# A rank-16 adapter term as a matmul of 16 rows or of all 128 rows

### What is the reference?

```python
def qat_lora_linear(x, W, b, A, B):          # A: 16 x in, B: out x 16
    Wq = fake_quant_weight(W)                # 8 bits, per tensor
    base = jnp.einsum('bsi,oi->bso', x, Wq) + b
    lora = jnp.einsum('bsr,or->bso', jnp.einsum('bsi,ri->bsr', x, A), B)
    return base + 2.0 * lora
...
x = _layernorm(x + attention(x))             # x: 8 x 2048 x 1024, causal, 16 heads
h = qat_lora_linear(x, W_fc, b_fc, A_fc, B_fc)        # 1024 -> 4096
h = jax.nn.gelu(h)
x = _layernorm(x + qat_lora_linear(h, W_proj, b_proj, A_proj, B_proj))   # 4096 -> 1024
```

### Which lines change?

From the second chunk on, the adapter's matmul takes all 128 rows: the whole packed tile of B's blocks, and as its other operand a buffer `UZ[r]` (one for each of the four row groups) that is zero outside rows 32r to 32r + 31. The four buffers are cleared by VectorE in the first chunk and filled from `UO`; for the later token blocks `factor` writes its four row groups into them, each in an instruction of its own. The first chunk keeps the matmul of 16 rows. `UO` is now one buffer instead of four.

```diff
--- before.py
+++ after.py
@@ -172,8 +172,9 @@
     UPt = at("UPt", [128, TC], BF16, 172032)
     PTMP = [at("PTMP%d" % i, [128, TC], F32, 172544 + 1024 * i) for i in range(2)]
     TSQ = [at("TSQ%d" % i, [128, TC], BF16, 174592 + 512 * i) for i in range(2)]
-    UO = [at("UO%d" % i, [128, 512], BF16, o) for i, o in
-          enumerate([175616, 182784, 183808, 184832])]
+    UO = at("UO", [128, 512], BF16, 175616)
+
+    UZ = [at("UZ%d" % r, [128, 512], BF16, 185856 + 1024 * r) for r in range(4)]
     HH = at("HH", [128, 32 * TC], BF16, 193024)
     OST = [at("OST%d" % i, [128, TC], F32, 176640 + 1024 * i) for i in range(4)]
     MB2 = at("MB2", [128, TC], F32, 180736)
@@ -256,6 +257,7 @@
     d_ad = sem("d_ad")
     s_um = sem("s_um")
     s_uo = sem("s_uo")
+    s_uz = sem("s_uz")
     s_fc = sem("s_fc")
     s_gelu = sem("s_gelu")
     s_upm = sem("s_upm")
@@ -637,7 +639,7 @@
             if t == 0:
                 e.wait_ge(s_q2, oc + 1)
             if oc == 0:
-                e.wait_ge(s_uo, t // 2 + 1)
+                e.wait_ge(s_uo, 5 + 4 * (t // 2) if t else 1)
                 e.wait_ge(s_xt, 8 * (t // 2) + 8)
                 if t:
                     e.wait_ge(s_upt, t)
@@ -651,9 +653,13 @@
                 e.matmul(BK[oc % 4][:, 0:TC], RTF[:, 1024 * oc + 128 * i:1024 * oc + 128 * i + 128],
                          XT16[:, 2048 * i + TC * t:2048 * i + TC * t + TC],
                          start=(i == 0), stop=False)
-            q, r = oc // 4, slice(32 * (oc % 4), 32 * (oc % 4) + 16)
-            e.matmul(BK[oc % 4][:, 0:TC], BSF[r, 128 * q:128 * q + 128],
-                     UO[t // 2][r, TC * (t % 2):TC * (t % 2) + TC], start=False, stop=True).then_inc(s_fc, 1)
+            q, r, o = oc // 4, oc % 4, TC * (t % 2)
+            if t:
+                lhs, rhs = BSF[:, 128 * q:128 * q + 128], UZ[r][:, o:o + TC]
+            else:
+                rows = slice(32 * r, 32 * r + 16)
+                lhs, rhs = BSF[rows, 128 * q:128 * q + 128], UO[rows, o:o + TC]
+            e.matmul(BK[oc % 4][:, 0:TC], lhs, rhs, start=False, stop=True).then_inc(s_fc, 1)
 
         DNB = [BK[4], BK[5], BK[1]]
 
@@ -921,10 +927,17 @@
             e.scalar_tensor_tensor(RSC[:, :], BK[bank + 1][:, 0:512], 1e-5, RSC[:, :], ALU.add,
                                    ALU.subtract).then_inc(s_l1, 1)
 
+
         def factor(nb):
             e.wait_ge(s_um, nb + 1)
-            e.tensor_scalar(UO[nb][:, :], BK[4 if nb == 0 else 3][:, 0:512], SML[:, 1:2],
-                            None, ALU.mult).then_inc(s_uo, 1)
+            if nb == 0:
+                e.tensor_scalar(UO[:, :], BK[4][:, 0:512], SML[:, 1:2], None,
+                                ALU.mult).then_inc(s_uo, 1)
+            else:
+                for r in range(4):
+                    rows = slice(32 * r, 32 * r + 32)
+                    e.tensor_scalar(UZ[r][rows, :], BK[3][rows, 0:512], SML[rows, 1:2], None,
+                                    ALU.mult).then_inc(s_uo, 1)
 
         e.wait_ge(d_w["tri"], 16)
         for j, (kind, g, _) in enumerate(ITEMS):
@@ -1021,6 +1034,13 @@
                 e.tensor_add(y2(t, dc), PTMP[n % 2][:, 0:TC], y2(t, dc)).then_inc(s_y2, 1)
                 if dc == 3 and t in (1, 3, 5):
                     factor((t + 1) // 2)
+                if dc == 5 and t == 0:
+                    for r in range(4):
+                        e.memset(UZ[r][:, :], 0.0).then_inc(s_uz, 1)
+                    e.wait_ge(s_uz, 4)
+                    for r in range(4):
+                        rows = slice(32 * r, 32 * r + 32)
+                        e.tensor_copy(UZ[r][rows, :], UO[rows, :]).then_inc(s_uo, 1)
             e.wait_ge(s_stm, 8 * t + 8)
             e.tensor_copy(MB2[:, :], BK[6][:, 0:TC]).then_inc(s_l2, 1)
             e.wait_ge(s_l2, 3 * t + 1)
```

### What did one profiled run look like?

How to read it: one execution, slowest core, us unless ns; L and a number is a source line. 1 busy time by engine, 2 the same in 40 slices (tenths; PEclk the granted TensorE clock), 3 DMA queues, 4 the chain that set the end, 5 groups by cost and what they waited for, 6 DMA issues and landing times.

```text
span 1164.9 us, 23529 instructions; the slowest of 8 cores (1162.0 to 1164.9 us)
## 1 busy us (share of the span) xinstructions
PE 1038.2 (89%) x8242; PEld 647.2 (56%) x8242; DVE 544.0 (47%) x1074; ACT 658.5 (57%) x982; POOL 75.9 (7%) x129
## 2 busy tenths in 40 slices
PE   4698888888888888997797999999999999999994
PEld 1232444443443444443366778687786877868674
DVE  2158787877887856689876201202011120111202
ACT  1145898898888988788541432524335253352532
POOL 5000011111111003201000000000000000000000
PEclk9899999999999999999899999999999999999997
DMA  9930343444554235767476000101001010010101
GB/s 118 164 105 19 109 122 110 134 121 119 161 143 121 83 127 165 178 201 235 130 229 221 22 16 1 37 2 37 2 1 37 2 37 1 1 37 1 37 1 37
DMA packets 42288, 99.78 MB, mean 86 GB/s; under 512 B 5824, under 2 KB 20288, under 8 KB 42176
## 3 DMA queue, kind: packets, MB, share of 16 engines
q0 software_dynamic: 22352, 53.68, 19.2%
q1 hardware_dynamic: 19824, 44.60, 12.2%
HBM read 98.98 MB, written 8.39 MB: 92 GB/s over the span
## 4 chain that ended last, share of the span: by engine, by line
PE 62%; ACT 13%; DVE 11%; issue 8%; DMA 5%; POOL 1%; ACTq 0%; DVEq 0%; SPq 0%; POOLq 0%
PE PSD L651 19%; PE PS L671 14%; ACT PT L748 9%; PE PSD L506 7%; PE PSD L671 5%; PE PSD L655 4%; DMA RDm<-ropeD 4%; DVE QK L936 2%; PE BIG L534 2%; PE BIG L538 2%; PE PSD L608 2%; ACT RD L717 2%; DMA STG<-wPRr 1%; PE PSD L517 1%; DVE MXW L879 1%
## 5 line engine op out<-in xcount | busy, mean ns | idle before, releaser
L748 ACT ACTIVATE PT<-PSD 128x1024 bf16<-128x1024 f32 (+1 forms) x320 | 277.0, 898 | 31.6 <-PE PSD L506 20.8
L651 PE MATMUL PSD<-XA,RTF 128*128 128x256 bf16 x2048 | 270.7, 276 | 6.4 <-ACT HH L797 5.4
L506 PE MATMUL PSD<-QK 96*64 96x512 bf16 (+7 forms) x1280 | 179.5, 355 | 58.1 <-ACT PT L748 29.4
L797 ACT ACTIVATE HH<-PSD,BFCS,SML 128x256 bf16<-128x256 f32 x256 | 141.9, 564 | 131.9 <-PE PSD L655 131.8
L651 PEld LDWEIGHTS PSD<-XA,RTF 128*128 128x128 bf16 x2048 | 181.8, 98 | 55.1 <-issue 8.5
L671 PE MATMUL PS<-HH,RTP 128*128 128x256 bf16 x1536 | 176.9, 274 | 0.0
L671 PEld LDWEIGHTS PS<-HH,RTP 128*128 128x128 bf16 x1536 | 149.3, 98 | 20.5 <-issue 1.7
L506 PEld LDWEIGHTS PSD<-QK 96*64 96x64 bf16 (+1 forms) x1280 | 59.7, 108 | 162.0 <-issue 155.9
L956 DVE TENSOR_SCALAR PT<-PT 128x1024 bf16<-128x1024 bf16 (+3 forms) x288 | 108.0, 382 | 54.6 <-ACT PT L748 53.6
L1021 DVE TENSOR_TENSOR XA<-PTMP,XA 128x256 bf16<-128x256 f32 x64 | 27.2, 425 | 184.4 <-ACT PTMP L806 184.3
L806 ACT ACTIVATE PTMP<-PS,BPRS,SML 128x256 f32<-128x256 f32 x48 | 27.0, 562 | 126.6 <-PE PS L676 126.6
(11 more groups left out here) (190 smaller groups left out, 1110.7 us busy)
## 6 DMA issues: line engine op xcount, KB each, us to landing
STG<-wFCr POOLq DMA_DIRECT2D x32, 512.0 KB, 3.9
STG<-wPRr POOLq DMA_DIRECT2D x32, 512.0 KB, 4.0
STG<-wPRr SPq DMA_DIRECT2D x32, 512.0 KB, 4.4
STG<-wFCr SPq DMA_DIRECT2D x20, 512.0 KB, 4.6
XR<-xT POOLq DMA_DIRECT2D x32, 256.0 KB, 3.9
out<-OST SPq DMA_DIRECT2D x64, 128.0 KB, 1.8
QX<-wFCr SPq DMA_DIRECT2D x12, 512.0 KB, 5.6
XA<-xT POOLq DMA_DIRECT2D x3, 1024.0 KB, 33.2
```

What stands on the lines that cost most here:

```text
L506: mm = e.matmul(PSD[slot][64 * hf:64 * hf + 64, 512 * i:512 * i + ext], KH[c % 2][i][0:rows, 128 * kt + 64 * hf:128 * kt + 64 * hf + 64], ...
L651: e.matmul(BK[oc % 4][:, 0:TC], RTF[:, 1024 * oc + 128 * i:1024 * oc + 128 * i + 128], XT16[:, 2048 * i + TC * t:2048 * i + TC * t + TC], ...
L748: e.activation(heads2(PTB[a % NPT], 0, ext), heads2(PSD[j % 2], 0, ext), AF.Exp, scale=ISQ).then_inc(s_exp, 1)
L797: e.activation(HH[:, TC * oc:TC * oc + TC], BK[oc % 4][:, 0:TC], AF.Gelu, bias=BFCS[:, oc:oc + 1], scale=SML[:, 2:3]).then_inc(s_gelu, 1)
```

### What were the times without the change?

| | |
|---|---|
| median of 3 runs | 1170.11 us (1168.2 to 1261.88) |
| profiled execution, its time | 1166.4 us |
| its span, slowest core | 1164.9 us (cores 1162.0 to 1164.9) |
| busy share of the span | TensorE 89%, weight loads 56%, ScalarE 57%, VectorE 47%, GpSimd 7% |
| chain that ended last, by line | L651 (up-projection) 19%, L671 (down-projection) 14% + 5%, L655 (adapter of the up-projection) 5% |
| granted TensorE clock, mean of a core | 0.973 to 0.977 |
| granted clock in the stretch 720 to 1140 us | 1.00 in each of seven windows of 60 us |

### What was predicted before the run?

The prediction took the feed-forward from the second chunk on to be bound by TensorE. 47 us saved less 5 us given back made 42 us, thus about 1128 us, range 1120 to 1138.

### Did it help?

Faster: a run takes 3.5% less time than it did.

| | before | after |
|---|---|---|
| median | 1169.15 us (4 runs) | 1128.49 us (4 runs, 1126.98 to 1241.47) |
| ratio after / before | | 0.9652, 95% interval 0.9627 to 0.9676 |
| profiled execution, its time | 1166.4 us | 1126.98 us |
| its span, slowest core | 1164.9 us | 1125.4 us |
| spacing of two output blocks in the up-projection | 1.19 us | 0.98 us |

What follows compares the result with a forecast made beforehand.

Steps and rivals of the forecast that it cites:

- The step that carried it: Up-projection, second chunk on: the 16-row adapter matmul loses about 0.10 us on either side through its partial rows.
- a matmul of 128 rows, three quarters zero, costs a plain step: Up-projection adapter matmul at 128 rows: one step of 0.11 us, so a block takes nine steps, 0.98 us.
- The sum: Feed-forward: 0.21 us saved in each of 224 up-projection blocks, 47 us, less 5 given back: 42 us net.
- What was given back: TensorE waiting for ScalarE's normalisation pause in each chunk: 0.6 to 0.9 us longer, 4 to 6 us in seven.
- VectorE's additions: New memsets, copies and four-part factors on VectorE, where it mostly idles: under 1 us.
- The rival that did not come: TensorE without gaps loses granted clock: average 0.91 over the last 480 us costs all 42 us, ending at 1170 us.

### Why was the prediction right?

**The main cause.** The kernel became 3.5% faster because the ninth matmul of each up-projection block, the adapter's, now takes 128 rows like the eight before it. With that matmul alone cut back to 32 rows, and every other part of the change kept, the kernel took 1168.05 us, a ratio of 0.9999 (0.9981 to 1.0017) to the kernel before.

**The step that carried it: about 0.10 us lost on either side of the 16-row matmul, not in it.** This held. The trace before shows weight loads that start only 0.01 us ahead of their matmul on the way into the 16-row matmul and on the way out of it, and 0.11 us ahead at a plain step; after the change they are 0.11 us ahead at the same places. With the 16-row matmul doubled, the step between the two was 0.12 us and the step out to the full matmul 0.20 us; with 64 rows the step out was 0.21 us, as with 16. The last section shows a change of height, from 128 to 96 rows in attention, that loses nothing, so this holds for the heights that were run. The Trainium skill, page TensorEngine Tiling (Array Packing), section Key Properties, says that changing the tiling mode, "not just tile", drains TensorE. The traces agree on where the loss comes; that it is a drain, none of them shows.

**That a matmul of 128 rows, three quarters zero, costs a plain step.** It was taken from the down-projection's adapter, 0.11 us. This held. Two such matmuls in a row in the up-projection start 0.11 us apart, and with one more in each of the 224 blocks the kernel took 1148.11 us, 19.6 us above the changed kernel's 1128.49.

**The sum.** Forecast was 47 us saved less 5 us given back, 42 us net; the medians fell by 40.7 us, from 1169.15 to 1128.49 us. By the traces a chunk of 256 tokens takes 66.09 or 64.36 us instead of 71.74 or 70.01, so 5.65 us less, although 0.83 us of waiting (1.05 less 0.22) has come in. The saving itself is thus 6.48 us per chunk, 45.4 us in seven. The forecast had 1.6 us too much, mainly for two reasons. A plain block saves 0.207 us, not 0.21: 21 blocks in a row took 24.99 us before and 20.63 us after. And in one block of each chunk the way out of the 16-row matmul fell into the wait for ScalarE, so that its loss wasn't there to be saved. That the end, 1128 us, was met within 0.5 us is in part luck: the forecast started from a median of 1170.11 us, 1 us above the later one, and this offsets part of what the two terms had too much.

**What was given back.** In each chunk ScalarE leaves the Gelu for the second layer norm, a pause of 4.11 us that didn't change. Forecast was 0.6 to 0.9 us more waiting of TensorE at its end, 4 to 6 us in all; it was 0.83 us, 5.8 us in all. TensorE fills the four PSUM banks sooner and then stands before the same Gelu. Over the runs the wait grew as the blocks came closer: 0.22 us at a spacing of 1.19 us, 0.61 at 1.09 and 1.05 at 0.98.

**VectorE's additions.** They were taken as costing under 1 us. They are 2.11 us of memsets and 1.24 us of copies once, and 3.08 us instead of 0.75 us for each of the three later `factor`s, which scale the adapter's small product. All lie in gaps of about 3.4 us in which VectorE otherwise waits for ScalarE. With all of them in place but a 32-row matmul, the ratio of 0.9999 has room for about 2 us either way, so that under 1 us is not contradicted but not shown either.

**The rival that did not come.** A denser TensorE might have lost clock. The granted clock stayed at 1.00 in each window of 60 us from 720 to 1080 us, with the loads of the weights busy for 51.5 to 52.5 us of each, where they were busy for 44 to 47 us before.

### What carries over to other kernels?

In a run of matmuls of 128 rows a single one of 16, 32 or 64 rows cost far more here than its columns: 0.20 us on top of a plain step of 0.11, with weights that weren't loaded ahead on the way in and on the way out. Where zeros can be put into one operand once, take the full height. Where they can't, putting the short ones side by side should help, since two 16-row matmuls in a row paid for the way in and the way out only once; that was run with the same rows and weights alone. Look for it as regular idle time of the weight loads put down to "issue" (54.5 us before 256 loads here). Before counting the gain, check how long the engine that empties PSUM pauses: banks that fill sooner turn part of the gain into a wait.

### What was not expected?

- The loss doesn't depend on how many rows are left out: 16, 32 and 64 rows all gave a spacing of 1.19 us.
- Here VectorE paid for columns, not rows: an instruction of `factor` over 32 rows and 512 columns took 0.732 to 0.759 us, and the one over 128 rows took 0.747 us, so that splitting it into four made it four times as long.
- Not every change of height loses. In attention, where the weights are 64 columns wide and the matmuls come in pairs, the kernel before goes from 128 rows to 96 and back to 128:

```profile
142.12 0.41 PE L534 MATMUL PS<-PT,VP 128*64 128x512 bf16 x2
142.34 0.41 PE L538 MATMUL PS<-PT,ONES 128*64 128x512 bf16 x2
142.55 0.41 PE L506 MATMUL PSD<-QK 96*64 96x512 bf16 x2
...
142.77 0.41 PE L506 MATMUL PSD<-QK 128*64 128x512 bf16 x2
...
142.34 0.14 PEld L506 LDWEIGHTS PSD<-QK 96*64 96x64 bf16 x2
...
142.55 0.14 PEld L506 LDWEIGHTS PSD<-QK 128*64 128x64 bf16 x2
```

The step into the pair of 96 rows is 0.21 us and the one out of it 0.22, like the 0.22 between the two pairs of equal height, and either load starts 0.21 to 0.22 us ahead of its matmul.

- A change of width loses as a change of height does. In the down-projection of the kernel before, the 32 matmuls with weights of 128 rows and 32 columns (L690) stand among full ones:

```profile
837.84 0.78 PEld L690 LDWEIGHTS PSD<-HH,APT 128*32 128x32 bf16 x32 [0.21 <-issue]
838.83 1.75 PEld L671 LDWEIGHTS PS<-HH,RTP 128*128 128x128 bf16 x17 [0.21 <-issue]
```

Their first matmul starts at 837.84 and the first full one behind them at 838.83, so neither load is ahead; the 32 themselves, each with weights of its own, take 0.99 us together with the way out. So height as such is not the rule: among full matmuls 16, 32 and 64 rows lose, and 32 columns too, while 96 rows beside 128 in attention don't. Why the line lies there, no run here shows.
